# Another order of work at the end of attention: early normalisation of the first head pairs, a separate bank for the last values

**Trace summary.** One profiled execution on the slowest core, in us unless ns is written; L12 is line 12 of the kernel. 1 busy time (PEld: TensorE's weight loads), 2 busy tenths in 40 slices (PEclk: granted clock), 3 DMA queues, 4 the chain that ended last, 5 costly groups with the idle time before them and its releaser, 6 DMA issues. The chain is left out here.

```text
span 567.1 us, 11179 instructions; the slowest of 8 cores (556.3 to 567.1 us)
## 1 busy us (share of the span) xinstructions
PE 481.5 (85%) x3856; PEld 350.1 (62%) x3856; DVE 419.6 (74%) x1198; ACT 318.5 (56%) x953; POOL 117.0 (21%) x127
## 2 busy tenths in 40 slices
PE   3867897798777899998987977987799999998897
PEld 1546575695552556686766755954685567777665
DVE  3975895786679878888786957956799588896521
ACT  0422893484762458786557943638632578685521
POOL 3000100670210013432400006812100032234100
PEclk9888899999887799999998999989889999999999
DMA  7872888000010300000000000000100200000000
GB/s 170 201 175 67 246 253 291 2 1 1 7 47 0 75 1 1 2 20 2 2 1 1 2 2 0 1 2 5 47 0 38 57 2 2 2 1 3 1 0 18
DMA packets 29895, 24.77 MB, mean 44 GB/s; under 512 B 17616, under 2 KB 28048, under 8 KB 29072
## 3 DMA queue, kind: packets, MB, share of 16 engines
q1 hardware_dynamic: 27216, 21.98, 14.4%
q10 hardware_dynamic: 2624, 2.08, 1.4%
HBM read 20.53 MB, written 2.82 MB: 41 GB/s over the span
## 5 line engine op out<-in xcount | busy, mean ns | idle before, releaser
L1293 POOL TENSOR_TENSOR work<-work,neg_half 128x4 f32<-128x4 f32 x16 | 16.5, 1031 | 112.0 <-DVE work L2049 112.0
L1398 PE MATMUL bank<-g_w,work 128*128 128x512 f32 x56 | 31.4, 700 | 9.3 <-DVE work L1959 5.8
L1959 DVE TENSOR_TENSOR work<-work 128x110 f32<-128x110 f32 (+20 forms) x236 | 38.5, 238 | 0.1
L348 PE MATMUL bank<-ident 128*128 128x512 bf16 x151 | 36.9, 380 | 0.0
L1807 DVE SCALAR_TENSOR_TENSOR work<-bank,conv_w,work 128x253 f32<-128x253 f32 (+2 forms) x72 | 29.3, 472 | 6.0 <-ACT work L1624 6.0
L268 PE MATMUL bank<-lut_one_hot,lut_diag 128*32 128x344 bf16 (+1 forms) x648 | 26.2, 322 | 8.6 <-DVE lut_one_hot L293 6.5
L1807 DVE SCALAR_TENSOR_TENSOR work<-psum_scores,conv_w,work 128x253 f32<-128x253 f32 (+2 forms) x72 | 29.1, 473 | 3.4 <-ACT work L1624 3.3
L1524 PE MATMUL bank<-o_w,work 128*128 128x256 f32 x128 | 30.5, 381 | 0.8 <-ACT work L1747 0.8
L1262 POOL TENSOR_TENSOR work<-work 128x512 f32<-128x512 f32 x16 | 21.5, 1342 | 45.3 <-ACT work L1667 45.3
L365 POOL TENSOR_TENSOR work<-work,neg_half 128x2 f32<-128x2 f32 x8 | 5.7, 715 | 116.2 <-DVE work L359 116.2
L268 PEld LDWEIGHTS bank<-lut_one_hot,lut_diag 128*32 128x32 bf16 x648 | 20.2, 105 | 15.3 <-issue 10.8
(11 more groups left out here) (284 smaller groups left out, 1307.0 us busy)
## 6 DMA issues: line engine op xcount, KB each, us to landing
qkv_w<-in_qkv_wT SPq DMA_DIRECT2D x1, 3072.0 KB, 22.4
gate_up<-in_gate_up SPq DMA_DIRECT2D x1, 2304.0 KB, 12.2
lut_index_bf<-scratch_index SPq DMA_DIRECT2D x12, 172.0 KB, 5.0
g_w<-in_g_wT SPq DMA_DIRECT2D x1, 2048.0 KB, 25.4
o_w<-in_o_wT SPq DMA_DIRECT2D x1, 2048.0 KB, 13.5
lut_index_bf<-scratch_index SPq DMA_DIRECT2D x12, 128.0 KB, 3.9
down<-in_down SPq DMA_DIRECT2D x1, 1152.0 KB, 16.6
work<-scratch_kk SPq DMA_DIRECT2D x8, 128.0 KB, 2.7
```

Of the source, the lines that this page charges most:

```text
L348: pe.matmul(bank, ones_and_zeros[:, 0:P], spread(ones_and_zeros, 1, 2), start=True, stop=True)
L1293: pool.tensor_tensor(rms, rms_b, C["neg_half"][:, 0:DREP], ALU.pow).then_inc(rms_ready, 1)
L1398: mm = pe.matmul(gate_bank[n], w["xnT"][:, k, chunk(c)], C["g_w"][:, k, g * 512:(g + 1) * 512], start=(k == 0), stop=(k == KD - 1))
L1959: dve.tensor_tensor(out, a, b, op).then_inc(inv_part[part], 1)
```

**Starting point.**

| | us |
|---|---|
| time before, median of 3 runs | 565.33 (563.34 to 566.97) |
| the profiled execution's own time | 568.81 |
| span of its slowest core, core 3 | 567.1, at a mean granted clock of 0.956 |
| span of its fastest core, core 6 | 556.3, at a mean granted clock of 0.972 |
| PE busy on core 3 | 481.5 (85%) |
| DVE busy | 419.6 (74%) |
| ACT busy | 318.5 (56%) |
| GpSimd (POOL) busy | 117.0 (21%) |

**Reference program.**

```python
# 32 heads of size 8, 8 key/value heads
attn = jnp.einsum('bhqd,bhkd->bhqk', q, k) * SCALE
attn = jnp.where(causal, -jnp.inf, attn)
attn = jax.nn.softmax(attn, axis=-1)
out = jnp.einsum('bhqk,bhkd->bhqd', attn, v)
x = x + out.transpose(0, 2, 1, 3).reshape(bs, seq_len, D_MODEL) @ wo.T
...
x = x + _L0_ffn_ref(_layernorm(x, axis=-1), ...)
```

**Modification.** PE transposes the outputs of pairs 0 and 1 ahead of the last unit's probabilities, and DVE normalises pair 0 before it copies them and pair 1 after. For this the wait on the exponentials is shortened for these pairs, and banks change places. The last unit's values go to bank 7, so they no longer wait for the copy of the unit before. Pairs 2 and 3 are transposed back to back behind the first heads' transpose. The wait for x moves from the end of attention into the layer norm's statistics, one for each half of x.

```diff
--- before.py
+++ after.py
@@ -348,9 +348,11 @@
         pe.matmul(bank, ones_and_zeros[:, 0:P], spread(ones_and_zeros, 1, 2), start=True, stop=True)
 
 
-def norm_stats(dve, x, w, stats, aggr, var_ready):
+def norm_stats(dve, x, w, stats, aggr, var_ready, x_done=None):
 
     for t in range(NT):
+        if x_done:
+            dve.wait_ge(*x_done(t))
         dve.bn_stats(w["bn6"][:, t, :], x[:, t, :]).then_inc(stats, 1)
     for t in range(NT):
         dve.wait_ge(stats, t + 1)
@@ -528,8 +530,9 @@
     k_pairs = split.k_flat.rearrange("p (t g n) -> p t g n", t=NT, n=P)
     key_size = NKV * 2 * SEQ // 2
     outT = ar.tensor[:, Q_TERMS_AT:Q_TERMS_AT + NKV * SEQ].rearrange("p (u n) -> p u n", n=SEQ)
-    out_bank = [banks[0], banks[1], banks[2], banks[3]]
-    head_bank, wo_bank = [banks[5], banks[2]], [banks[0], banks[1]]
+    out_bank = [banks[0], banks[2], banks[1], banks[3]]
+    head_bank, wo_bank = [banks[4], banks[5]], [banks[0], banks[2]]
+    value_bank = lambda u: banks[7] if u == NKV - 1 else banks[6]
     keys = C["keys"][:, 0:key_size].bitcast(BF16).rearrange("p (g e n) -> p g e n", e=2, n=SEQ)
     qT = C["keys"][:, key_size:].bitcast(BF16).rearrange("p (a n) -> p a n", n=SEQ)
     v32, mask = C["v32"], C["causal_bf"]
@@ -627,7 +630,10 @@
         def weigh_values(u):
             pe.wait_ge(probsT_dve, 2 * (u + 1))
             pe.wait_ge(probsT_act, u + 1)
-            if u:
+            if u == units - 1:
+
+                pe.wait_ge(pair_exp, GROUPS * units)
+            elif u:
 
                 pe.wait_ge(outT_ready, u)
             else:
@@ -635,17 +641,18 @@
                 pe.wait_ge(qT_dve, 2)
             for j in range(GROUPS):
                 rows = slice(32 * j, 32 * j + 32)
-                pe.matmul(banks[6][rows, 0:SEQ], v32[:, 0, u, :],
+                pe.matmul(value_bank(u)[rows, 0:SEQ], v32[:, 0, u, :],
                           probsT[u % 2][:, j, 0:2, :].rearrange("p b n -> p (b n)"), start=True, stop=False,
                           skip_group_check=True)
-                mm = pe.matmul(banks[6][rows, P:SEQ], v32[:, 1, u, :],
+                mm = pe.matmul(value_bank(u)[rows, P:SEQ], v32[:, 1, u, :],
                                probsT[u % 2][:, j, 2, :], start=False, stop=True, skip_group_check=True)
             mm.then_inc(pv_mm, 1)
 
         def transpose_out(pair):
             pe.wait_ge(outT_ready, 2 * pair + 2)
             pe.wait_ge(first_exp, GROUPS * units)
-            pe.wait_ge(pair_exp, GROUPS * units)
+
+            pe.wait_ge(pair_exp, GROUPS * units if pair >= 2 else 2 * (2 * units - 2))
             for t in range(NT):
                 for i in range(2):
                     at = (2 * t + i) * P
@@ -687,13 +694,14 @@
                 weigh_values(u - 2)
             if u + 1 < units:
                 score_pair(u + 1, 0)
+        transpose_out(0)
+        transpose_out(1)
         transpose_probs(units - 1)
         weigh_values(units - 2)
-        for pair in range(units // 2 - 1):
-            transpose_out(pair)
         weigh_values(units - 1)
         transpose_heads(0)
-        transpose_out(units // 2 - 1)
+        transpose_out(2)
+        transpose_out(3)
         project_heads(0)
         transpose_heads(1)
         project_heads(1)
@@ -773,7 +781,7 @@
 
         def copy_out(u):
             dve.wait_ge(pv_mm, u + 1)
-            dve.tensor_copy(outT[:, u, :], banks[6][:, 0:SEQ]).then_inc(outT_ready, 1)
+            dve.tensor_copy(outT[:, u, :], value_bank(u)[:, 0:SEQ]).then_inc(outT_ready, 1)
 
         def copy_probs(u, m):
             dve.wait_ge(probsT_mm, 3 * u + m + 1)
@@ -807,8 +815,12 @@
         for u in range(1, units + 1):
             if u < units:
                 pair_maxima(u, 1)
+            if u == units:
+                normalise(0)
             for m in range(2):
                 copy_probs(u - 1, m)
+            if u == units:
+                normalise(1)
             if u + 1 < units:
                 first_maxima(u + 1)
             if u >= 2:
@@ -816,15 +828,15 @@
             if u + 1 < units:
                 pair_maxima(u + 1, 0)
         copy_out(units - 1)
-        for pair in range(units // 2):
-            normalise(pair)
+        normalise(2)
+        normalise(3)
         for t in range(NT):
             dve.wait_ge(wo_mm, t + 1)
             dve.tensor_tensor(x[:, t, :], x[:, t, :], wo_bank[t][:, 0:D], ALU.add).then_inc(x_done, 1)
-        dve.wait_ge(x_done, NT)
-
-
-def experts_layer(block, sem, C, ar, banks, x, arrived=None):
+    return x_done
+
+
+def experts_layer(block, sem, C, ar, banks, x, x_done, arrived=None):
 
 
 
@@ -999,7 +1011,7 @@
 
     @block.vector
     def _(dve):
-        norm_stats(dve, x, w, stats, aggr, var_ready)
+        norm_stats(dve, x, w, stats, aggr, var_ready, lambda t: (x_done, t + 1))
         norm_apply_beside_gpsimd(dve, x, w, rstd_ready, xn_ready)
 
         dve.wait_ge(xnT_ready, 1)
@@ -2257,8 +2269,8 @@
                     arrived["folded"] = (sem("weights_folded"), DH // 2 + 2)
                     arrived["zeroed"] = (sem("systems_zeroed"), 1)
                 with nc.Block() as block:
-                    attention_layer(block, lambda name: sem("attn_" + name), C, ar, banks, x, arrived)
-                    experts_layer(block, lambda name: sem("moe_" + name), C, ar, banks, x, arrived)
+                    x_done = attention_layer(block, lambda name: sem("attn_" + name), C, ar, banks, x, arrived)
+                    experts_layer(block, lambda name: sem("moe_" + name), C, ar, banks, x, x_done, arrived)
                     delta_layer(block, sem, C, ar, banks, x, dram, x_prev, prev_out, next_in, arrived)
                     if b == n_seq - 1:
                         lut_layer(block, lambda name: sem("last_" + name), C, ar, banks, x_prev, token_rows(out[b]), b)
```

**After the run.** The edit saved 1.2% of the run time.

The changed kernel took 557.96 us (median of 4 runs, 557.14 to 559.31) against 565.14 us for the kernel before (4 runs, 563.34 to 566.97). That is 7.2 us less by the two medians. The ratio is 0.9879, with a 95% interval of 0.9854 to 0.9904: 1.2% faster, or 6.8 us. The forecast was 561.1 us, between 558.4 and 564.6; the kernel came out faster than that range.

A forecast was written before the change was run, and what follows sets the result against it. Latency of hand-overs between TensorE and VectorE was taken to bound attention's end: 0.9 + 1.1 + 0.2 = 2.2 us a sequence, 4.4 in all, 565.3 to 560.9. With smaller losses named, it predicted 561.1 us, range 558.4 to 564.6.

The forecast's parts named there:

- hand-overs between TensorE and VectorE: End of attention, each sequence: small pieces passed between the engines bind, no busy engine; shortening them gains 2.2 us a sequence.
- the twelve transposes ahead of the last values: Before the last values' matmuls: output transposes taking 1.53 us all move away, part of a net 0.9 us.
- the two normalisations ahead of the heads' first transpose: After the last values' copy: two of four pairs get normalised before it instead, part of the 1.1 us gain.
- the 0.25 us ahead of the statistics: Layer norm's start: statistics begin on the first half of x without this wait, gaining 0.2 us.
- 0.9 us up to the last values: Last values' matmuls bound by the copied probabilities alone, starting near 332.9 instead of 333.8: net gain 0.9 us.
- 1.1 us from their copy to the heads' last transpose: Last values' copy to heads' last transpose: 0.42 + 0.4 + 1.6 = 2.4 us instead of 3.5, gaining 1.1 us.
- 0.2 us at the statistics: Statistics start on the first half of x without the 0.25 us wait: gain of 0.2 us a sequence.
- slip by 0.4 us: Last transpose of probabilities: eight transposes ahead take about 1.0 us, idle time was 0.65 us, so it starts 0.4 us later.
- a start of 332.9 us: Last values' matmuls: predicted start instead of 333.8, with the 0.4 us delay of the last probabilities' transpose included.
- small losses: End of attention: pair 1's normalisation delays a values copy by some 0.1 us; the next stage may wait for GpSimd.
- a later copy of the values before the last: VectorE near the end of attention: pair 1's normalisation can delay this copy by some 0.1 us.
- The rival, the granted clock: End of attention: denser work costing 0.01 of clock adds 6.8 us, giving 567.7; no chance of its own stated.

The follow-up runs named there:

- the reordered kernel: Changed kernel with the last values back in the common bank and all four normalisations behind the last values' copy; ratio to the kernel before 1.0025.

**Why the prediction was right in its mechanism and too small in its size.**

**The main cause.** Attention ends with a chain of short steps between TensorE and VectorE, once in each of a core's two sequences, and the change makes that chain shorter. From the last unit's first exponentials to the start of the next layer's statistics it took 14.12 us before and takes 11.09 us now, the same within some hundredths on every core at full clock. That is 3.03 us a sequence and 6.1 us in all. The cores' spans fell by 6.4 us on average (559.7 to 553.3), at an unchanged mean clock (0.9733 and 0.9734). The time fell by 7.2 us, from 565.14 to 557.96 by the medians, and by 6.8 us by the ratio of 0.9879.

**What held.** The prediction said that hand-overs between TensorE and VectorE bound the end, not a busy engine, and that what follows moves up with it. Both held: VectorE's busy time stayed (419.6 and 419.2 us), and from the second statistics to its last instruction the fastest core took 225.6 us before and after. The waits that it named went away: the twelve transposes ahead of the last values, the two normalisations ahead of the heads' first transpose, and the 0.25 us ahead of the statistics. Undone one at a time in the changed kernel, the last values' own bank was worth 0.75 us a sequence (with it undone TensorE waited 0.67 us for VectorE's copy of the unit before). The early normalisation of two pairs was worth 1.80 us (with it undone TensorE stood idle for 1.73 us ahead of the heads' first transpose). Put alone into the kernel before, the split wait for x was worth 0.34 us. What is left of the 3.03, 3.03 - 0.75 - 1.80 - 0.34 = 0.14 us, is TensorE's order of transposes by itself. With the bank and the early normalisations both undone the chain took 13.64 us at full clock, which is 11.09 + 0.75 + 1.80: the two parts add up. That order is still what the two large parts need: pairs can't be normalised before they are transposed, and in the kernel before twelve transposes stood between the two last units' values, so that a bank alone had nothing to spare there (read from the trace, not run: the copy that the bank frees the values from ended near 6.0 us, and the values started at 6.91).

**The step that failed: the sizes of the terms.** The prediction summed 0.9 us up to the last values, 1.1 us from their copy to the heads' last transpose and 0.2 us at the statistics, 2.2 us a sequence; measured were 3.03. All three terms were too small, the first two most.

- Up to the last values it had 0.9 us; the trace shows 1.29. It let the transpose of the last probabilities slip by 0.4 us, taking about 1.0 us for the eight transposes put ahead of it and 0.65 us for the idle time there. That transpose slipped by only 0.20 us and the values behind it by 0.17: TensorE began the next group 0.93 us after the start of the eight, while the last of them was still shown as busy (321.14 + 1.09 = 322.23, the next group at 322.07). Then the last values started 0.80 us after those of the unit before, and 0.09 us after ScalarE's copy of the last probabilities had ended (324.27 against 323.58 + 0.60), so that they were indeed bound by the copied probabilities. The slip explains 0.2 of the 0.4 us that were missing here; the other 0.2 stood in a start of 332.9 us for which the prediction shows no working.
- From the last values' copy to the heads' last transpose it had 1.1 us, from 3.5 to 2.4. Measured were 3.54 and 2.10, so 1.44. The transposes of the last pair followed 0.15 us after the copy's end and not 0.4, as TensorE already had the pair before in hand; and 1.53 us, not 1.6, led from there to the heads' transpose.
- For the statistics it had 0.2 us; from the start of the add to that of the statistics it took 1.10 and 0.77, so 0.33. Not only the idle 0.25 us went: the first statistics start 0.08 us before the second add's end (329.74 against 328.97 + 0.85 = 329.82). Between the heads' last transpose and the add 0.04 us were lost, which no term had.

So each estimate was rounded towards the safe side, by 0.1 to 0.4 us, and the same error counted twice, once for each sequence: 2 x 0.83 = 1.7 us. Another 0.2 us had been taken off the sum for small losses. That is 1.9 of the 3.0 us between the forecast gain of 4.2 us (565.3 to 561.1) and the measured 7.2. One of those small losses, a later copy of the values before the last, didn't occur: in both kernels that copy started 0.97 us after its values.

**The rest, 7.2 - 6.1 = 1.1 us (0.7 by the ratio).** The interval of the ratio, 5.4 to 8.3 us of 565, holds 6.1 as well. Two things point to a remainder. In the profiled execution of the kernel before two of eight cores ran at half clock in part of their first attention's end, and their chains took 16.1 and 15.5 us instead of 14.1, which is 0.4 us on the mean of the cores; none of the changed kernel's cores did. And the slowest core stood 4.5 us above its execution's mean before, and 3.1 us after. With one profile of each kernel, only four executions of the changed one, and a scatter of that distance of 0.9 to 1.4 us from one execution of the kernel before to another, it stays open whether the remainder belongs to the change.

**The rival, the granted clock.** The forecast's strongest way to end slower was a denser end that costs clock, at 6.8 us for 0.01 of mean clock. It didn't happen: mean clocks were equal. The price was too high as well: it came from two cores, and 320 records of cores of the kernel before give 4.0 us. The reverse, that a busier end gains by clock, also fell: with nine more matmuls in the idle gaps of the kernel before the ratio was 0.999 (0.996 to 1.002).

But the clock did act in half-way versions. With TensorE's new order and the split wait kept, but the bank and the early normalisations undone, the chain was 0.48 us shorter at full clock, and the ratio still 1.0025 (0.9996 to 1.0055), with the mean clock down to 0.9660. In 7 of the 16 ends of its profiled execution part of the chain ran at 1.2 GHz, and there it took 14.7 to 15.0 us, longer than the 14.12 of the kernel before at full clock. With the bank alone undone the mean clock was 0.9696, and the time rose by 3 us where the chain accounts for 1.5. So the chain's gain reached the time in full only where the clock didn't fall with it; why the clock fell in these two kernels and not in the changed one isn't shown. The clock also acts far behind the end: from the second statistics to the last instruction a core of the reordered kernel took 223.4 us, where a core of the changed kernel took 225.6, and in the 30 us that begin 49 us behind these statistics the first had a granted clock of 1.00 and the second 0.89.

Put ahead of the statistics of the changed kernel, 1.7 us of small copies on VectorE brought a granted clock of 0.71 in the 11 us behind, on a core that has 1.00 there without them. The Trainium skill ("TensorE: Matmul & The Clock Gate", "What's actually happening") says that throttled is the default state and that activity releases the throttle. This run agrees in direction, as TensorE gets its next work later in it, and so do the filled gaps, with no end of 16 at half clock against two in the kernel before.

**The chances.** The kernel became 1.2% faster. A gain of over 1% had been given 0.20 and one within 1% 0.76. The path's 6.1 us are 1.1% of 565, so with the terms measured rightly the first would have been the likelier.

**What to carry to other kernels.**

Where two engines hand small pieces to each other, count the hand-overs that end last and write down, for each, the start-to-start distance of like groups in the trace; adding durations and a round allowance for every gap made a gain of 3.03 us look like 2.2. Move work that is ready early ahead of the last arrival on both engines at once: the transposes moved without the normalisations and the bank (with the split wait) spared 0.5 us of chain and no time at all, all parts together 3 us of chain in each sequence. A bank of its own for the last piece was worth having here because nothing else stood any more between it and its predecessor; the Trainium skill advises to use all 8 PSUM banks ("Perfetto Trace Analysis", "Matmul Optimizations"), and here the one bank was worth 0.75 us of chain a sequence.

**What the runs showed of the hardware that was not expected.**

- The chain's marks repeat within 0.05 us over cores at full clock (14.11 to 14.12 us before and 11.09 to 11.10 after in the second sequence, 14.09 to 14.14 and 11.06 to 11.10 in the first), while the spans of the same cores differ by 6 to 11 us. A mark taken from a near point of the trace decides what the whole time can't.
- Twelve copies of 128x64 from PSUM on VectorE took 1.66 us, where 12 x 0.25 = 3.0 had been assumed from reciprocals of 128x16. Each copy is shown as 0.21 us long, and each began 0.13 us after the one before: back to back, these small instructions overlap in the trace.
- A delay of 1.7 us in each of the two ends came with 1.3 us more than twice its length, and with a mean clock of 0.9666 instead of 0.9734.
- A core at half clock in the first end (granted clock 0.50 from 91 to 97 us) took 1.99 us for the four projection matmuls that took 1.13 us elsewhere. Timeline of the kernel before, core 0, first sequence:

```profile
90.82 1.99 PE L665 MATMUL psum_scores<-wo,work 128*128 128x256 f32 x4
```
